# The per-step projection of a graph network: float32 products against three one-pass products, with points kept in PSUM

### Which function is being tuned?

```python
def layer(xyz, points, w):              # called twice, x = layer(ctx_4096, x, fside)
    sq = jnp.sum(xyz * xyz, axis=1)
    d2 = sq[:, :, None] + sq[:, None, :] - 2.0 * jnp.einsum('bdn,bdm->bnm', xyz, xyz)
    _, idx = jax.lax.top_k(-d2, 8)
    idx_t = jnp.transpose(idx, (0, 2, 1))[:, None, :, :]
    for i in range(4):
        shortcut = points
        p = jnp.where(points >= 0, points, 0.01 * points)
        g = jnp.take_along_axis(p[:, :, None, :], idx_t, axis=3)
        c = jnp.einsum('oi,bin->bon', w[i], p)
        gn = jnp.einsum('oi,bikn->bokn', w[i], g)
        points = (c + gn.sum(axis=2)) / 9.0 + shortcut
    return points
# x (2, 256, 512), ctx_4096 (2, 512, 512), fside (2, 256, 256), all float32
```

### What was edited?

Step 0 still projects in float32. From step 1 on, `p` and W are each cut into a high part, a negated low part scaled up by 2^12, and a "mid" part (the scaled sum), all float32r; hi*hi and lo*lo go into one PSUM bank, mid*mid into another. VectorE joins `main*(1 + 2^-12) - mid` into `proj`, and the split into `proj_hi` and `proj_lo` follows from SBUF. `points` stays in PSUM: ScalarE seeds the mix banks in step 1 and later mixes accumulate on them; the factor 1/9 is folded into the W parts. The W parts are made by ScalarE and GpSimd in the first part, and W arrives transposed. GpSimd makes `p_mid` in each step and adds the identity to `near`, which ScalarE makes straight from the marks; the mask operation on VectorE goes. Steps 1 and 4 are written out, steps 2 to 3 and 5 to 7 are loops on TensorE.

```diff
+UP = 2.0 ** 12
+EPS = 2.0 ** -12
+SHRINK = 1.0 - 2.0 ** -13
...
+        p_slope = [squares[b][:, 0:CT, :] for b in range(B)]
+        p_up = [sb(f"p_up{b}", [P, CT, N], F32) for b in range(B)]
+        p_hi = [sb(f"p_hi{b}", [P, CT, N], F32R) for b in range(B)]
+        p_neg_lo = [sb(f"p_neg_lo{b}", [P, CT, N], F32R) for b in range(B)]
+        p_mid = [sb(f"p_mid{b}", [P, CT, N], F32R) for b in range(B)]
+        main_up = [xyz_sb[b][:, 0:DT // 2, :].rearrange("q t (j c) -> q (t j) c", c=C) for b in range(B)]
+        proj = [xyz_sb[b][:, DT // 2:DT, :].rearrange("q t (j c) -> q (t j) c", c=C) for b in range(B)]
         proj_hi = [sb(f"proj_hi{b}", [P, NT, C], F32R) for b in range(B)]
         proj_lo = [sb(f"proj_lo{b}", [P, NT, C], F32R) for b in range(B)]
...
+        points = [[bank[0], bank[1]], [bank[2], bank[3]]]
+        first_proj_ps = [[bank[4], bank[5]], [bank[6], bank[7]]]
+        main_ps = [bank[4], bank[5]]
+        mid_ps = [bank[6], bank[7]]
...
+            def p_mid_tile(b, t, s):
+                pool.wait_ge(p_neg_lo_ready[b], nth(s, t))
+                nc.gpsimd.tensor_tensor(p_mid[b][:, t, :], p_hi[b][:, t, :].bitcast(F32),
+                                        p_neg_lo[b][:, t, :].bitcast(F32), ALU.add).then_inc(p_mid_ready[b], 1)
+            def add_self(b):
+                for r in range(NT):
+                    pool.wait_ge(near_copied[b], r + 1)
+                    nc.gpsimd.tensor_tensor(near[b][:, r, rows(r)], near[b][:, r, rows(r)].bitcast(F32),
+                                            ident[:, :], ALU.add).then_inc(near_ready[b], 1)
...
+            pool.wait_ge(w_hi_ready, W_COUNT)
+            pool.wait_ge(w_ninth_ready, W_COUNT)
+            for s in range(W_COUNT):
+                nc.gpsimd.tensor_tensor(w_neg_lo[:, s, :, :], w_hi[:, s, :, :].bitcast(F32), w_ninth[:, s, :, :],
+                                        ALU.subtract).then_inc(w_neg_lo_ready, 1)
+            pool.wait_ge(w_hi_eps_ready, W_COUNT)
+            pool.wait_ge(w_neg_lo_ready, W_COUNT)
+            for s in range(W_COUNT):
+                nc.gpsimd.tensor_tensor(w_mid[:, s, :, :], w_hi_eps[:, s, :, :], w_neg_lo[:, s, :, :].bitcast(F32),
+                                        ALU.add).then_inc(w_mid_ready, 1)
+            add_self(0)
+            add_self(1)
+            with pool.Fori(1, STEPS) as s:
+                for b in range(B):
+                    for t in range(CT):
+                        p_mid_tile(b, t, s)
...
             def make_near(b):
                 for r in range(NT):
-                    act.wait_ge(maskT_done[b], r + 1)
-                    nc.scalar.copy(near[b][:, :, rows(r)],
-                                   maskT_ps[b][r][:, :].rearrange("q (t n) -> q t n", n=P)).then_inc(near_ready[b], 1)
+                    act.wait_ge(markedT_done[b], r + 1)
+                    nc.scalar.activation(near[b][:, :, rows(r)],
+                                         markedT_ps[b][r][:, :].rearrange("q (t n) -> q t n", n=P), ACT.Relu,
+                                         scale=TAKEN_SCALE, bias=taken_bias[:, 0:1]).then_inc(near_copied[b], 1)
+            def scale_w(to, by, ready):
+                for s in range(W_COUNT):
+                    nc.scalar.mul(to[:, s, :, :], w_sb[:, s, :, :], by).then_inc(ready, 1)
+            def x_up(b):
+                for t in range(CT):
+                    nc.scalar.mul(points_up[b][:, t, :], x_sb[b][:, t, :], UP).then_inc(x_up_ready[b], 1)
+            def seed(b, t):
+                act.wait_ge(points_up_ready[b], t + 1)
+                nc.scalar.mul(points[b][t][:, :], points_up[b][:, t, :], EPS).then_inc(seeded[b], 1)
+            def slope(b, t, s):
+                act.wait_ge(mixed[b], (s - 1) * CT + t + 1)
+                nc.scalar.mul(p_slope[b][:, t, :], points[b][t][:, :], UP * SLOPE).then_inc(slope_ready[b], 1)
+            def p_hi_tile(b, t, s):
+                act.wait_ge(p_up_ready[b], nth(s, t))
+                nc.scalar.mul(p_hi[b][:, t, :], p_up[b][:, t, :], SHRINK / UP).then_inc(p_hi_ready[b], 1)
+            def scale_main(b, h, s):
+                act.wait_ge(main_done[b], nth(s, h))
+                nc.scalar.mul(main_up[b][:, tiles_of(h), :], main_ps[h][:, :].rearrange("q (t c) -> q t c", c=C),
+                              1.0 + EPS).then_inc(main_up_ready[b], 1)
+            def split_hi(b, h, s):
+                act.wait_ge(proj_ready[b], nth(s, h))
+                nc.scalar.copy(proj_hi[b][:, tiles_of(h), :], proj[b][:, tiles_of(h), :]).then_inc(hi_ready[b], 1)
+            def second_half(s):
+                p_hi_tile(1, 0, s)
+                scale_main(0, 0, s)
+                p_hi_tile(1, 1, s)
+                scale_main(0, 1, s)
+                split_hi(0, 0, s)
+                split_hi(0, 1, s)
+                scale_main(1, 0, s)
+                scale_main(1, 1, s)
+                split_hi(1, 0, s)
...
             copy_keyT(0)
+            act.wait_ge(w_loaded, 16 * W_COUNT)
+            scale_w(w_hi, SHRINK / (NEIGHBOURS + 1), w_hi_ready)
             pair_norms(1)
+            scale_w(w_ninth, 1.0 / (NEIGHBOURS + 1), w_ninth_ready)
+            act.wait_ge(w_hi_ready, W_COUNT)
             for s in range(W_COUNT):
-                act.wait_ge(wT_done, s + 1)
-                nc.scalar.copy(wT[:, s, :, :], wT_ps[s][:, :].rearrange("q (t c) -> q t c", c=C)).then_inc(wT_copied, 1)
+                nc.scalar.mul(w_hi_eps[:, s, :, :], w_hi[:, s, :, :].bitcast(F32), EPS).then_inc(w_hi_eps_ready, 1)
+            act.wait_ge(x_loaded[0], 16)
+            x_up(0)
             copy_keyT(1)
-            split_hi(0, 0)
+            act.wait_ge(consts_ready, 6)
+            first_split_hi(0)
             make_near(0)
-            split_hi(1, 0)
+            first_split_hi(1)
             make_near(1)
-            with act.Fori(1, STEPS) as s:
-                for b in range(B):
-                    split_hi(b, s)
+            act.wait_ge(x_loaded[1], 16)
+            x_up(1)
+            p_hi_tile(0, 0, 1)
+            seed(0, 0)
+            p_hi_tile(0, 1, 1)
+            seed(0, 1)
+            seed(1, 0)
+            seed(1, 1)
+            second_half(1)
+            with act.Fori(2, STEPS) as s:
+                slope(0, 0, s)
+                split_hi(1, 1, s - 1)
+                slope(0, 1, s)
+                p_hi_tile(0, 0, s)
+                p_hi_tile(0, 1, s)
+                slope(1, 0, s)
+                slope(1, 1, s)
+                second_half(s)
+            split_hi(1, 1, STEPS - 1)
+            for b in range(B):
+                for t in range(CT):
+                    act.wait_ge(mixed[b], (STEPS - 1) * CT + t + 1)
+                    nc.scalar.copy(x_sb[b][:, t, :], points[b][t][:, :]).then_inc(out_copied[b], 1)
...
             def nearest(b, r):
-                k = b * NT + r + 1
                 dve.wait_ge(keys_made[b], r + 1)
                 if r >= 1:
                     dve.wait_ge(keyT_copied[b], r)
                 nc.vector.max(out=top8[:, b, r, :], in_=keys[b][:, r, :]).then_inc(top8_found, 1)
-                dve.wait_ge(top8_found, k)
+                dve.wait_ge(top8_found, b * NT + r + 1)
                 nc.vector.match_replace(out=marked[:, b, r, :], in_to_replace=top8[:, b, r, :],
-                                        in_values=keys[b][:, r, :], imm_value=TAKEN).then_inc(top8_marked, 1)
-                dve.wait_ge(top8_marked, k)
-                nc.vector.tensor_scalar(out=mask[b][:, r, :], in0=marked[:, b, r, :], scalar1=TAKEN, scalar2=None,
-                                        op0=ALU.is_equal).then_inc(mask_ready[b], 1)
-            def split_lo(b, s):
+                                        in_values=keys[b][:, r, :], imm_value=TAKEN).then_inc(marks_ready[b], 1)
+            def first_split_lo(b):
                 for h in range(2):
-                    dve.wait_ge(hi_ready[b], 2 * s + h + 1)
-                    tiles = slice(h * HALF, (h + 1) * HALF)
-                    nc.vector.tensor_tensor(proj_lo[b][:, tiles, :],
-                                            proj_ps[b][h][:, :].rearrange("q (t c) -> q t c", c=C),
-                                            proj_hi[b][:, tiles, :].bitcast(F32), ALU.subtract).then_inc(lo_ready[b], 1)
-            def update(b, t, s):
-                dve.wait_ge(mixed[b], s * CT + t + 1)
+                    dve.wait_ge(hi_ready[b], h + 1)
+                    nc.vector.tensor_tensor(proj_lo[b][:, tiles_of(h), :],
+                                            first_proj_ps[b][h][:, :].rearrange("q (t c) -> q t c", c=C),
+                                            proj_hi[b][:, tiles_of(h), :].bitcast(F32), ALU.subtract).then_inc(lo_ready[b], 1)
+            def first_points(b, t):
+                dve.wait_ge(x_up_ready[b], t + 1)
+                dve.wait_ge(mixed[b], t + 1)
                 nc.vector.scalar_tensor_tensor(
```

(277 more changed lines are left out.)

7 lines of the change are left out of this document (3 added, 4 removed).

### What did one profiled run look like?

One profiled execution on the slowest core, in us unless ns is written; L12 is line 12 of the kernel. 1 busy time (PEld: TensorE's weight loads), 2 busy tenths in 40 slices (PEclk: granted clock), 3 DMA queues, 4 the chain that ended last, 5 costly groups with the idle time before them and its releaser, 6 DMA issues.

```text
span 146.5 us, 1747 instructions
## 1 busy us (share of the span) xinstructions
PE 141.6 (97%) x661; PEld 115.2 (79%) x661; DVE 88.2 (60%) x145; ACT 36.4 (25%) x69; POOL 1.2 (1%) x9
## 2 busy tenths in 40 slices
PE   6999999999999999999999999999999999999991
PEld 1566568888788888888888888888888888888880
DVE  0565996999475367437744774377347635764431
ACT  3685060565401310230033003300320131013100
POOL 3000000000000000000000000000000000000000
PEclk9999999999999999999999999999999999999999
DMA  4993000000000000000000000000000000000033
GB/s 152 339 396 116 0 0 0 4 2 0 0 4 0 0 0 0 0 0 0 0 0 0 0 0 0 0 0 0 0 0 0 0 0 0 0 0 0 0 143 143
DMA packets 2819, 4.76 MB, mean 33 GB/s; under 512 B 256, under 2 KB 768, under 8 KB 2816
## 3 DMA queue, kind: packets, MB, share of 16 engines
q1 hardware_dynamic: 2816, 4.72, 9.0%
HBM read 3.67 MB, written 1.05 MB: 32 GB/s over the span
## 4 chain that ended last, share of the span: by engine, by line
PE 92%; DMA 3%; DVE 1%; ACT 1%; SPq 1%; issue 0%
PE bank L376 40%; PE bank L365 38%; PE bank L321 9%; DMA xyz_sb<-in_ctx_dram 3%; PE bank L334 1%; PE bank L353 1%; PE bank L346 1%; SPq L135 1%; PE bank L339 1%; PE bank L419 1%; DVE square_sum L230 0%; DVE square_sum_lo L233 0%; DVE points L281 0%; ACT squares L164 0%; ACT square_sum_hi L169 0%
## 5 line engine op out<-in xcount | busy, mean ns | idle before, releaser
L365 PE MATMUL bank<-wT,p 128*128 (+1 forms) x256 | 56.8, 379 | 0.1
L365 PEld LDWEIGHTS bank<-wT,p 128*128 128x128 f32 x256 | 48.4, 190 | 7.0 <-issue 0.3
L193 ACT CAST proj_hi<-bank 128x512 fp32r<-128x512 f32 x32 | 18.8, 587 | 84.8 <-PE bank L365 84.8
L274 DVE TENSOR_TENSOR proj_lo<-bank,proj_hi 128x512 fp32r<-128x512 f32 x32 | 21.9, 691 | 28.2 <-ACT proj_hi L193 28.2
L376 PE MATMUL bank<-near,proj_hi 128*128 128x512 f32 x128 | 35.8, 402 | 0.0
L376 PE MATMUL bank<-near,proj_lo 128*128 128x512 f32 x128 | 34.2, 389 | 0.0
L281 DVE SCALAR_TENSOR_TENSOR points<-bank,points 128x512 f32<-128x512 f32 x32 | 22.1, 692 | 17.0 <-PE bank L376 17.0
L376 PEld LDWEIGHTS bank<-near,proj_lo 128*128 128x128 f32 x128 | 24.0, 188 | 5.1
L376 PEld LDWEIGHTS bank<-near,proj_hi 128*128 128x128 f32 x128 | 23.9, 188 | 4.7
L238 DVE SCALAR_TENSOR_TENSOR p<-points 128x512 f32<-128x512 f32 x32 | 22.0, 691 | 1.0
L321 PE MATMUL bank<-xyz_sb 128*128 128x512 f32 (+3 forms) x64 | 18.5, 444 | 0.0
(11 more groups left out here) (34 smaller groups left out, 32.7 us busy)
## 6 DMA issues: line engine op xcount, KB each, us to landing
xyz_sb<-in_ctx_dram SPq DMA_DIRECT2D x8, 256.0 KB, 4.2
points<-in_x_dram SPq DMA_DIRECT2D x2, 512.0 KB, 6.2
out_dram<-points SPq DMA_DIRECT2D x4, 256.0 KB, 2.0
w_sb<-in_fside_BxSxS_dram SPq DMA_DIRECT2D x2, 256.0 KB, 6.9
```

Source lines behind the costliest of these rows:

```text
L193: nc.scalar.copy(proj_hi[b][:, h * HALF:(h + 1) * HALF, :], proj_ps[b][h][:, :].rearrange("q (t c) -> q t c", c=C)).then_inc(hi_ready[b], 1)
L274: nc.vector.tensor_tensor(proj_lo[b][:, tiles, :], proj_ps[b][h][:, :].rearrange("q (t c) -> q t c", c=C), proj_hi[b][:, tiles, :].bitcast ...
L365: mm = nc.tensor.matmul(to, p[b][:, t, rows(m)], weight(t), start=(t == 0), stop=(t == CT - 1))
```

### How long did it take before?

| what | value |
|---|---|
| time, median of 3 (lowest to highest) | 148.77 us (148.16 to 150.9) |
| span of the profiled execution | 146.5 us |
| TensorE products busy | 141.6 us (97%) |
| TensorE weight loads busy | 115.2 us (79%) |
| VectorE busy | 88.2 us (60%) |
| ScalarE busy | 36.4 us (25%) |
| GpSimd busy | 1.2 us (1%) |
| chain of waits: TensorE's share | 92% (mix L376 40%, projection L365 38%, Gram L321 9%) |
| granted TensorE clock | 1.000 |

### What happened to the run time?

Run time went up by 1.3%.

The changed kernel takes 151.0 us (median of 4, 150.02 to 151.13). The ratio to the kernel before is 1.0129, 95% interval 1.0075 to 1.0183: slower by 1.3%, where 4% faster was forecast. All ratios leave out executions over 1.5% longer than the fastest of the same kernel; of the kernel before these are 3 of 23, at 150.9 to 151.0 us. The profiled execution's span is 149.3 us, against 146.5 us.

What follows compares the result with a forecast made beforehand. TensorE was taken to bound the steps, 14.17 us each, with slack on VectorE and ScalarE. Sum: 148.8 - 6.6 (projections) - 0.9 (before the loop) + 1.5 (step 1 waits) = 142.8 us, between 139.0 and 147.8.

Steps and rivals of the forecast that it cites:

- TensorE's term: Projections in the steps: 48 one-pass products of 256 columns at 0.12 us, 5.8 us instead of 6.7; 6.6 us less over seven steps.
- The step that failed: Loop steps: VectorE's 11.0 us, ScalarE's 9.6 and four GpSimd additions at about 1.1 us fit in 13.2 us; some tenths lost.
- the late values of the forecast: Step 1: batch 1's values pass six VectorE operations per batch and ScalarE's seeding, so TensorE waits some 1.5 us more.
- The first part: In front of the loop: W's transposes (1.04 us on TensorE) and eight mask operations go, giving about 0.9 us.
- The rival named in the forecast: Steps: GpSimd takes 2 us or more, or slows VectorE; that chain sets about 14.7 us, ending near 152.5; slower 0.14.

### Why was the prediction wrong?

**The main cause.** The change gives GpSimd four additions a step (`p_mid = p_hi + p_neg_lo`), and they hold up VectorE's operations with two SBUF inputs. `p_neg_lo`, which VectorE makes from `p_hi` and `p_up`, both 128x512 in SBUF, takes 0.69 us when GpSimd is idle and 1.6 to 1.8 us when it starts just behind one of the additions (1.29 us), as half of the 28 do: it ends 0.55 us behind the addition, as if it began its work when the addition was over. TensorE waits for it. With the additions left out, and the third product reading another operand without a wait for them, the kernel took 141.04 us instead of 151.0 (ratio to the kernel before 0.946 instead of 1.013); with as many additions on data that nobody used, it took 150.44 us. Of the 10 us between 141.04 and 151.0 some 7.5 are the waits, and 2.4 a fall of TensorE's clock behind two of them: with the waits filled by products of zeros the clock stayed up and the kernel took 148.59 us. The Trainium skill, "GPSIMD Engine Reference", section 8 (Key points), says that GpSimd shares its SBUF interfaces with VectorE, with contention for VectorE instructions that have two SBUF inputs. The traces agree, and give the size: `p_neg_lo` grows by 0.9 to 1.1 us, nearly the whole rest of the addition.

**TensorE's term was right.** The forecast took 0.12 us for a one-pass product of 256 columns, worked out between half a 512-column product and the bare weight load; measured 0.12. By it a step was to be 0.95 us shorter; without the additions the step fell from 14.17 to 13.03 us, by 1.14.

**The step that failed: that the four additions on GpSimd just fit into a step and only some tenths of a microsecond a step are lost.** The sum had no term even for these tenths, and the forecast asked only whether each engine's busy time fits into the step and whether the values arrive in time. They fit: 5.2 us of GpSimd, and TensorE never waited for `p_mid`. What it left out is that two engines' times are not independent: the 16 VectorE operations were counted at 0.69 us each, 11.0 us a step, and took 12.3, against 10.2 without the additions. The addition itself, put at 1.1 us, took 1.29; as TensorE never waited for its result, this cost time only through `p_neg_lo`. The loss was 0.88 us a step (13.91 against 13.03). The loop step came out at 13.91 us instead of 13.2, so steps 2 to 7 gave 1.6 us and not 5.7.

**Step 1 was mis-sized most.** The forecast saw batch 1's values pass late through VectorE and ScalarE in step 1 and put that at 1.5 us more waiting. Step 1 took 18.91 us, 4.7 more than before. Without the additions it took 13.63, 0.6 more than a loop step, so the late values of the forecast cost 0.6 us and not 1.5, and most of the excess is the same cause as above: two `p_neg_lo` of batch 0 took 2.6 us from start to end and a `p_up`, also with both inputs in SBUF, 1.29, all ahead of batch 1's values. The waits that follow (1.5 and 1.1 us of idle TensorE) then brought a second loss that was not forecast: the granted clock fell to 0.50 for 6.8 us. With products of zeros in the idle stretches the clock stayed at 1.00, step 1 took 16.23 us, and the kernel 148.59 us. So of step 1's excess over 13.63 us the clock cost 2.7 us and the waits 2.6.

**The first part gave nothing that stands out, and not 0.9 us.** Step 1 began at 43.95 us before; in the four profiled kernels with the changed first part it began at 43.77 to 44.19 us. The place of batch 0's norms, moved behind the last but one tile of the Gram product, was not looked at: TensorE waited 1.2 us for batch 0's keys at their transposes, a wait that is gone with the norms back at their old place. There step 1 began at 43.47 us in the one profiled execution; what that is worth in the end was not settled, as the executions of that kernel differ by the clock (147.65 to 148.16 us at 1.000, 149.27 to 151.2 us below).

**The rival named in the forecast was the right one in kind.** It said that GpSimd might take 2 us or slow VectorE, and so set a step of 14.7 us. VectorE was slowed, but the loop step (13.91 us) stayed under the 14.17 us of before, and the loss came in step 1. The forecast gave "slower" a chance of 0.14, and 0.16 to the 2% on either side in which the result lies, though the trace of before has no addition of GpSimd's beside a VectorE operation on two SBUF tiles; that made this way unknown, not unlikely.

### What carries over to other kernels?

Work given to an idle GpSimd is not free: look at which VectorE operations will run at the same time, and let those have an operand in PSUM, or put the additions where VectorE does not read two SBUF tiles. Neither was tried here. Where the two do meet, count their times one after the other before adding up busy times engine by engine: here 1.84 us passed from the start of an addition to the end of a `p_neg_lo` that began 0.23 us behind it, against 1.29 + 0.69 = 1.98 us. And the price of a wait in front of TensorE is not its length alone: behind two waits of 1.5 and 1.1 us near each other the clock fell in most executions, which cost 2.7 us more.

### What was not expected of the hardware?

- A VectorE operation with one operand in PSUM runs beside GpSimd undisturbed: `p_up` (two in 1.27 us at 104.74, under an addition from 104.90 to 106.20) and the joins (673 to 686 ns over all 28) keep their time. So does an operation with a single input in SBUF: the search that marks the neighbours (MATCH_REPLACE8) takes 0.68 us at 27.87 under a GpSimd addition, as it does without one. One with both inputs in SBUF waits nearly to the addition's end.

```profile
104.74 1.27 DVE L406 SCALAR_TENSOR_TENSOR p_up<-bank,squares 128x512 f32<-128x512 f32 x2
...
104.90 1.30 POOL L183 TENSOR_TENSOR p_mid<-p_hi,p_neg_lo 128x512 fp32r<-128x512 f32 x1 [0.63 <-DVE p_neg_lo L413]
```

- The one that comes second waits, also when that is GpSimd. This second case stands at one place of the program, in front of the steps, and is the same in the traces of all five kernels with the change (0.80 us). In the changed kernel a `p_up` with both inputs in SBUF began at 38.52 and ended at 39.21 at its usual 0.69 us, and a GpSimd addition of 128x128 that began under it, at 38.73, took 0.80 us where the median of the eight is 0.46:

```profile
38.52 0.69 DVE L399 SCALAR_TENSOR_TENSOR p_up<-points_up 128x512 f32<-128x512 f32 x1
...
38.73 0.80 POOL L189 TENSOR_TENSOR near<-near,ident 128x128 fp32r<-128x128 f32 x1 [1.07 <-ACT near L253]
```

  In the steps it is always VectorE that comes second: each of GpSimd's additions is released by one `p_neg_lo`, and the next `p_neg_lo` follows at once. So all 28 additions keep 1.28 to 1.31 us.
- Whether the clock falls behind the same two waits differs from one execution to the next: mean clock 0.974 to 0.988 in all four of the changed kernel, 1.000 in four of ten executions of the kernel with batch 0's norms at their old place, whose profiled execution shows the same two waits (1.53 and 1.13 us). The kernel before, which has no such waits, was at 0.988 and 0.989 in 2 of 19 executions. What decides it stays open.
